# Small values' weights and product between text and image values, small sums on GpSimd, one store on ScalarE's queue

## The diff under test

The weights of the small values are loaded between those of the text values and those of the image values, and their product moves ahead of the turned scores of head group 0, into bank 5 in place of bank 7. All four steps of `values_b` come after those scores, followed at once by `small_sums`; `turn_maxima(1)` now stands ahead of `sum_groups`. ScalarE copies the small values out earlier, and takes the copies of values ahead of the inverse of the sums. The sum of the small exponentials over four keys moves from one reduction on VectorE to two additions on GpSimd. The store of the second piece of the result is issued by ScalarE.

```diff
-            for g in range(2):
-                sp.dma_start(wv[g][:, :, :], wv_d[g]).then_inc(w_v[g], 16)
+            sp.dma_start(wv[0][:, :, :], wv_d[0]).then_inc(w_v[0], 16)
             for g in range(2):
                 sp.dma_start(wvs[:, g, :, :], wvs_d[g]).then_inc(w_vs[g], 16)
+            sp.dma_start(wv[1][:, :, :], wv_d[1]).then_inc(w_v[1], 16)
...
-            for n, (b, cols) in enumerate(RESULTS):
+            for n in (0, 2):
+                b, cols = RESULTS[n]
                 sp.wait_ge(res_done, n + 1)
                 sp.dma_start(out_d[b][:, cols], res[:, b, cols]).then_inc(stored, 16)
...
             pe.wait_ge(small_keys_set, 4)
-            pe.wait_ge(cv_set, 3)
-            pe.wait_ge(w_v[1], 16)
-            values_b((0, 1))
+            for g in range(2):
+                pe.wait_ge(w_vs[g], 16)
+                mm = small_part(g, wvs, vs_at)
+            mm.then_inc(vs_done, 1)
             pe.wait_ge(sub_small, 1)
             pe.wait_ge(sub_2, 1)
             pe.wait_ge(kp_set, 1)
             turned_scores_of(0)
-            values_b((2, 3))
-            pe.wait_ge(sub_2, 2)
-            for g in range(2):
-                pe.wait_ge(w_vs[g], 16)
-                mm = small_part(g, wvs, vs_at)
-            mm.then_inc(vs_done, 1)
+            pe.wait_ge(vs_out, 1)
+            pe.wait_ge(cv_set, 3)
+            pe.wait_ge(w_v[1], 16)
+            values_b((0, 1, 2, 3))
+            pe.wait_ge(sel_set, 2)
+            small_sums()
+            pe.wait_ge(z_row, 2)
+            turn_maxima(1)
             pe.wait_ge(p_exp[0], 2)
             pe.wait_ge(sums_set, 2)
             sum_groups()
-            pe.wait_ge(vs_out, 1)
-            pe.wait_ge(z_row, 2)
-            turn_maxima(1)
-            pe.wait_ge(sel_set, 2)
-            small_sums()
             turned_scores_of(1)
...
             values_out(va_at, 1, slice(64, 128), va_out)
+            act.wait_ge(vs_done, 1)
+            nc.scalar.activation(vs_part[:, :], vs_at, ACT.Copy).then_inc(vs_out, 1)
             act.wait_ge(sub_2, 2)
...
-            act.wait_ge(vs_done, 1)
-            nc.scalar.activation(vs_part[:, :], vs_at, ACT.Copy).then_inc(vs_out, 1)
-            act.wait_ge(z_done, 1)
-            nc.scalar.activation(rz[:, :], sums_at, ACT.Ln).then_inc(z_ln, 1)
-            act.wait_ge(z_ln, 1)
-            nc.scalar.activation(rz[:, :], rz[:, :], ACT.Exp, scale=-1.0).then_inc(z_inv, 1)
             act.wait_ge(vb_done, 1)
             act.wait_ge(va_out, 1)
             values_out(vb_at, 1, slice(0, N_TXT), vb_out)
             values_out(vb_at, 0, slice(64, 128), vb_out)
             act.wait_ge(vb_out, 2)
             values_out(va_at, 0, slice(0, N_TXT), va_out)
+            act.wait_ge(z_done, 1)
+            nc.scalar.activation(rz[:, :], sums_at, ACT.Ln).then_inc(z_ln, 1)
+            act.wait_ge(z_ln, 1)
+            nc.scalar.activation(rz[:, :], rz[:, :], ACT.Exp, scale=-1.0).then_inc(z_inv, 1)
...
+            b, cols = RESULTS[1]
+            act.wait_ge(res_done, 2)
+            act.dma_start(out_d[b][:, cols], res[:, b, cols]).then_inc(stored, 16)
...
-            dve.wait_ge(exp_small, 1)
-            nc.vector.tensor_reduce(all_sets(z_g), sets_by_key(p_small), AX_X, ALU.add).then_inc(sum_small, 1)
...
+            pool.wait_ge(exp_small, 1)
+            by_set = view(p_small[:, 0:], (BLOCK // 2, N_SETS), (B * HP, N_SML // 2), (1, B * HP))
+            pairs = view(half_sums[:, 0:], (2 * B * HP, N_SETS), (B * HP, 2), (1, B * HP))
+            nc.gpsimd.tensor_tensor(pairs, by_set[:, :, 0:2, :], by_set[:, :, 2:4, :], ALU.add).then_inc(pair_sums, 1)
+            pool.wait_ge(pair_sums, 1)
+            nc.gpsimd.tensor_tensor(all_sets(z_g), pairs[:, :, 0, :], pairs[:, :, 1, :], ALU.add).then_inc(sum_small, 1)
             pool.wait_ge(inv_2, 1)
-            pool.wait_ge(exp_small, 1)
```

More of the change, by code:

```diff
@@ L117, in build @@
         z_g = sb("z_g", [128, 2, NC, 2, HP * B])
+        half_sums = sb("half_sums", [128, N_SETS * 2 * B * HP])
         vs_part = sb("vs_part", [128, C])
@@ L146, in build @@
                              "sel_cleared", "sel_set", "cleared", "sums_set"))
-        sum_cleared, spread_set = sem("sum_cleared"), sem("spread_set")
+        sum_cleared, spread_set, pair_sums = sem("sum_cleared"), sem("spread_set"), sem("pair_sums")
         rest_set, turned_set, cv_cleared, cv_set, kp_set, small_keys_set = (
@@ L234, in build @@
         va_at, vb_at, vs_at, sums_at, last_turned, last_heads = (
-            ps[:, 4, 0:C], ps[:, 5, 0:C], ps[:, 7, 0:C], ps[:, 6, 0:S], pair_of(0), ps[:, 6, 0:S])
+            ps[:, 4, 0:C], ps[:, 5, 0:C], ps[:, 5, 0:C], ps[:, 6, 0:S], pair_of(0), ps[:, 6, 0:S])
         def of_group(x, g):
```

## The program it belongs to

```python
h_txt = _sdpa(q, _heads(ehs_txt @ to_k_w), _heads(ehs_txt @ to_v_w))
h_obj = _sdpa(q, _heads(ehs_obj @ to_k_object_w), _heads(ehs_obj @ to_v_object_w))
h_oth = _sdpa(q, _heads(ehs_oth @ to_k_others_w), _heads(ehs_oth @ to_v_others_w))
h_ip = _sdpa(q, _heads(ehs_ip @ to_k_ip_w), _heads(ehs_ip @ to_v_ip_w))
out = _merge(h_txt) + _merge(h_obj) + _merge(h_oth) + _merge(h_ip)
out = out @ to_out_w + to_out_b + residual
```

## The kernel as it stood

| | |
|---|---|
| Time before, median of 3 | 49.56 us (49.05 to 50.52) |
| The profiled execution's own time | 48.41 us |
| Its span, slowest core (core 4) | 46.4 us (cores 45.8 to 46.4) |
| PE busy | 40.2 us (87%) |
| DVE, ACT, POOL busy | 29.2, 20.5, 17.8 us |
| Chain that ended last: PE, DMA, DVE, ACT, SyncE's sequencer | 39, 20, 14, 9, 6% |
| Granted TensorE clock | 0.99 to 1.00 on every core |

### Its profile

One profiled execution on the slowest core, in us unless ns is written; L12 is line 12 of the kernel. 1 busy time (PEld: TensorE's weight loads), 2 busy tenths in 40 slices (PEclk: granted clock), 3 DMA queues, 4 the chain that ended last, 5 costly groups with the idle time before them and its releaser, 6 DMA issues.

```text
span 46.4 us, 1389 instructions; the slowest of 8 cores (45.8 to 46.4 us)
## 1 busy us (share of the span) xinstructions
PE 40.2 (87%) x566; PEld 30.3 (65%) x566; DVE 29.2 (63%) x77; ACT 20.5 (44%) x39; POOL 17.8 (38%) x43
## 2 busy tenths in 40 slices
PE   0999999959969999999999999989969799999300
PEld 0999965619949985749788448428548776786100
DVE  0771505067758979597696999987899990000700
ACT  0820713760000007779025896995899385004000
POOL 4993003994039980410999400000019940000000
PEclk9999999999999999999999999999999999999999
DMA  0199699999999999999999975210000000000062
GB/s 0 20 270 270 46 249 295 308 246 311 335 330 315 349 336 322 318 300 309 353 319 247 231 183 134 84 30 0 0 0 0 0 14 0 0 0 0 0 220 63
DMA packets 3397, 7.89 MB, mean 170 GB/s; under 512 B 384, under 2 KB 1536, under 8 KB 3392
## 3 DMA queue, kind: packets, MB, share of 16 engines
q1 hardware_dynamic: 3312, 7.67, 56.6%
q10 hardware_dynamic: 80, 0.15, 1.4%
HBM read 7.49 MB, written 0.33 MB: 169 GB/s over the span
## 4 chain that ended last, share of the span: by engine, by line
PE 39%; DMA 20%; DVE 14%; ACT 9%; SPq 6%; issue 4%; DVEq 1%
DMA wk<-in_wk 20%; PE ps L414 5%; PE ps L496 4%; ACT pT L624 4%; PE ps L364 4%; PE ps L385 3%; DVE qt L737 3%; PE ps L390 3%; DVE p L741 3%; PE ps L338 3%; PE ps L457 2%; PE ps L450 2%; PE ps L426 2%; ACT pT L691 2%; PE ps L475 2%
## 5 line engine op out<-in xcount | busy, mean ns | idle before, releaser
L330 PE MATMUL ps<-xq,wq 128*128 128x256 f32 (+1 forms) x18 | 5.4, 429 | 0.0
L502 PE MATMUL ps<-zeros 128*128 128x64 bf16 x76 | 4.2, 241 | 1.1 <-DVE zeros L758 1.1
L502 PEld LDWEIGHTS ps<-zeros 128*128 128x128 bf16 x76 | 4.1, 129 | 1.1 <-DVE zeros L758 1.1
L906 POOL TENSOR_TENSOR s<-s,m_g 128x616 f32<-128x616 f32 (+1 forms) x4 | 3.8, 992 | 2.1 <-ACT s L613 2.1
L330 PEld LDWEIGHTS ps<-xq,wq 128*128 128x128 f32 (+1 forms) x18 | 3.3, 208 | 1.6 <-issue 0.9
L914 POOL TENSOR_TENSOR p<-p_small,z_g 128x32 f32<-128x32 f32 x2 | 1.0, 516 | 8.6 <-DVE z_g L840 8.6
L756 DVE COPY wkh<-wk 128x256 f32<-128x256 f32 x8 | 3.4, 468 | 1.3 <-DMA wk<-in_wk 1.2
L353 PE MATMUL ps<-cc,wkh 128*128 128x154 f32 (+1 forms) x24 | 3.6, 299 | 0.6 <-DVE wkh L756 0.6
L646 ACT ACTIVATE kn<-ps 64x154 f32<-64x154 f32 (+1 forms) x2 | 0.5, 265 | 7.7 <-PE ps L364 7.7
L624 ACT ACTIVATE pT<-ps 128x1024 f32<-128x1024 f32 x4 | 3.9, 1018 | 0.0
L353 PEld LDWEIGHTS ps<-cc,wkh 128*128 128x128 f32 (+1 forms) x24 | 3.1, 172 | 1.1 <-issue 1.0
(11 more groups left out here) (103 smaller groups left out, 87.1 us busy)
## 6 DMA issues: line engine op xcount, KB each, us to landing
wks<-in_wks SPq DMA_DIRECT2D x2, 640.0 KB, 10.3
wv<-in_wv SPq DMA_DIRECT2D x2, 640.0 KB, 13.4
wvs<-in_wvs SPq DMA_DIRECT2D x2, 640.0 KB, 16.9
wk<-in_wk SPq DMA_DIRECT2D x4, 256.0 KB, 8.6
xq<-in_xq SPq DMA_DIRECT2D x2, 288.0 KB, 4.7
cc<-in_cc SPq DMA_DIRECT2D x1, 512.0 KB, 7.6
wo<-in_wo SPq DMA_DIRECT2D x2, 160.0 KB
xn<-in_xn SPq DMA_DIRECT2D x1, 320.0 KB, 15.3
```

Of the source, the lines that this page charges most:

```text
L330: mm = nc.tensor.matmul(turned_at(c), wq[rows, k, c * 128:(c + 1) * 128], xq[k][:, 0:T2], start=(k == 0), stop=(k == 1))
L502: nc.tensor.matmul(ps[:, 7, 0:WARM], zeros[:, :], zeros[:, 0:WARM], start=True, stop=True)
L906: nc.gpsimd.tensor_tensor(of_group(s_1[:, n - 2, :, :], g), of_group(s_1[:, n - 2, :, :], g), over_keys(m_g, n, g), ALU.add).then_inc(s_su ...
```

## Measured

The kernel now needs 1.3% less time.

Over 22 executions of each kernel, the changed one took 48.30 us and the one before 48.69 us (medians). In some executions of either kernel a few cores take longer, so the ratio is taken over the undisturbed executions alone; it is 0.9869, 95% interval 0.9829 to 0.9909: about 0.64 us faster (0.0131 x 48.69), well clear of noise, and within 2%. The 49.56 us from which the prediction started was the median of only three of these executions.

The account below looks back on a forecast made before the run. The prediction took a chain of waits through TensorE and VectorE in turn, ending with the queue of stores, as the bound. Gains of 0.1 + 0.4 = 0.5 us from 49.56 us gave 49.05 us, range 48.5 to 49.7.

Parts of the forecast that it names:

- moving the sums to GpSimd shortens nothing: Small sums' logarithm on ScalarE: said to start at 31.28 us, straight after group 0's exponentials end at 31.2; gain nothing.
- The turn ahead of the group sums, 0.1 us: TensorE's turn of the logarithms' row: ready at 32.12 but turned about 32.3; with group sums behind it, 0.1 us sooner.
- the second turned scores: On TensorE, behind the turn and 1.08 us of other work: claimed to start about 0.2 us later.
- VectorE's normalising of the last heads: The step the chain takes on VectorE: claimed not to wait for the second turned scores, leaving a net gain of 0.1 us.
- The store on ScalarE, 0.4 us: End of the kernel: middle store on ScalarE lets the last start one issue of 0.43 us sooner; gain 0.4 us.
- lands after the same 1.8 us: Last store at the kernel's end: claimed to take an unchanged 1.8 us to land after its earlier start.
- The loads, no wait: Last large load, now the image values' weights: said to land at 27.9 us, wanted about 28.7, so no wait.

## Review

### Why the forecast was too small, and its range too high

The prediction was: 0.1 us from turning the log row ahead of the group sums, 0.4 us from the store on ScalarE, nothing from the small sums on GpSimd, no wait from the reordered loads; 49.05 us, range 48.5 to 49.7. Measured: 48.30 against 48.69 us, ratio 0.9869 (0.9829 to 0.9909), about 0.64 us.

**The main cause of the gain is two holds on one instruction, removed together: 0.42 of the 0.66 us that the traces show.** TensorE's turn of the log row (`turn_maxima(1)`, which brings the small groups' logarithms into the queries of head group 1) waited both for the row itself, which VectorE's reduction of the small exponentials delayed, and for the group sums that stood ahead of it in TensorE's list. With the small sums moved to GpSimd in the kernel before and nothing else, the turn did not move (4.03 us after the start of the exponential of `p_2`, ScalarE's last exponential ahead of group 0) and the gain at the result's first addition was 0.00 us. With the rest of the change but the small sums on VectorE the turn came at 3.93: 0.10 us. With both, 3.61: 0.42 us. The other 0.24 us come from the store. The earlier copy on ScalarE has a share in the 0.42 us, as it lets both the row and the group sums be ready sooner; with it and the moved sums, but the old order, the gain was 0.14 us.

**The step that failed: "so moving the sums to GpSimd shortens nothing: the logarithm is held by ScalarE".** The two inputs of the logarithm's start ended 0.05 us apart in the profile before: the reduction at 31.16 us, the exponentials at 31.21. I took the later for the one that counts. It was the earlier one that held: the logarithm started 0.12 us after the reduction's end (31.28), and with the sums put back on VectorE in the changed kernel it again started 0.11 us after it, ScalarE idled 0.21 us for it and the logarithm came 0.32 us later than in the changed kernel. The exponentials on the same engine would have let it start before they ended. An engine's end in the profile is not the earliest start of what follows it: ScalarE, when nothing held it, started the logarithm at 30.96 with the exponentials ending at 31.08, 0.12 us before their end; before, it started 0.07 us after it, and those 0.19 us are the reduction's hold.

Of the 0.32 us by which the logarithm came sooner than in the kernel before, 0.19 came from the sums (3.04 to 2.85 us with the sums moved alone), and 0.13 from ScalarE itself, whose exponentials of group 0 start 0.12 us sooner once the copy of the small values fills the idle time ahead of `p_2`. A copy added there for that purpose alone gave the same 2.72 us. The Trainium skill, page "ScalarE: Activation LUTs", section "What ACT_TABLE_LOAD costs", says that back-to-back activations overlap by about 93 ns. The changed kernel's trace agrees for the exponential of `p_2` and the next one (28.24 + 1.00 to 29.16: 0.08 us); in the kernel before, where ScalarE was idle ahead of `p_2`, the same two did not overlap (28.24 + 1.00 to 29.27: 0.03 us apart).

**The turn ahead of the group sums, 0.1 us:** the size agrees, as 0.10 us was measured with the sums on VectorE. But the order did not earn it by itself: the earlier copy on ScalarE, which the forecast left out, also makes the group sums end sooner. With the sums on GpSimd, that copy and the old order, the turn came at 3.89 us, already 0.14 us sooner than before; the order and the values' work put in front of the turn are worth the rest, 3.89 - 3.61 = 0.28 us. The order alone, without the copy and with the sums on VectorE, was not run. The forecast held that the second turned scores would then start 0.2 us later; they started 0.06 us sooner (4.88 against 4.94), because the turn had moved by 0.42 us, and not 0.1, with the group sums behind it. That VectorE's normalising of the last heads does not wait for them was right: in the kernel that had the turn first but the values in their old places the second turned scores started 0.87 us later, and VectorE's last normalising still came sooner (7.02 us after the start of the exponential of `p_2`, against 7.25).

**The store on ScalarE, 0.4 us: right in its mechanism, too large in size; it gave 0.24 us.** Counted from the first addition of the result, the last store was issued 0.41 us sooner (43.42 - 42.44 = 0.98 us after it, against 44.25 - 42.86 = 1.39), as forecast. With all three stores back on SyncE the end took 3.53 us in place of 3.30. What failed is that the last store "lands after the same 1.8 us": with three issues in a row the DMA engines ran dry before the last piece, 0 GB/s for a slice of 0.075 us; with them close together the bytes leave in one block, the medians of the cores from issue to landing are 1.8 to 2.0 us against 1.7 to 1.8, and SyncE's wait for the last landing was 1.5 us on the slowest core against 1.3. The Trainium skill, page "DMA: Bandwidth & Descriptors", section "Issuing engines are not separate DMA queues", says that issuing on several engines saves only the sequencer's time of issue, as all transfers run on the same 16 DMA engines; the trace agrees: one issue took 0.43 us, and 0.24 us of it were gained.

**The loads, no wait:** right. The image values' weights landed 1.6 us before they were used on the slowest core, and 0.4 us before on the core with least to spare. What the forecast missed is what moving the values' work buys: it is neither a gain by itself nor beside the point. With the sums on GpSimd and the turn first, but the values left in their old places, the kernel took 1.0243 of the time before (1.0114 to 1.0373): TensorE idled 0.97 us ahead of the turn, and the copies of the values came out late. The values' products and the small sums in front of the turn are the filling that makes the early turn affordable.

**The range** missed by 0.2 us because it was hung on 49.56 us, a median of three executions from 49.05 to 50.52, while the profiled one had taken 48.41. Over 22 executions the kernel before stands at 48.69. With the gain as measured, 49.56 us would have given 48.9, inside the range, and 48.69 us with the gain as forecast would have given 48.2; it was the starting point, more than the sum, that put the time outside.

### What to carry to other kernels

When two waits for one instruction end within a tenth of a microsecond of each other, the later end does not say which one holds it: here the one that ended 0.05 us sooner, on another engine, held. Price the change by taking each away and then both, since 0.00 and 0.10 us apart were 0.42 us together. Moving an instruction ahead in an in-order engine needs other work to put into the time that it waits; the kernel that made the move with the values and the small sums left behind it reached its result 0.7 us later. A store on a second queue saves at most the issue time, and less once the pieces share the DMA engines; and a forecast of a time should start from all executions known, the profiled one included, not from a median of three.

### What the runs showed of the hardware that was not expected

Idle time on ScalarE ahead of one exponential moved the start of the next. After the exponential of `p_2` was released by VectorE out of 0.42 us of idle time, the next exponential started 1.03 us behind it, 0.03 us after its end; with a copy running ahead of `p_2`, it started 0.91 us behind it, 0.08 to 0.09 us before its end. It was so on all eight cores of every kernel traced: 1.03 us in the three without a copy there (before, sums on GpSimd alone, turn first), 0.91 us in the four with one, and the filler copy alone switched it. The exponential of `p_2` itself did not start sooner or later for it. It is no rule for every activation: in the kernel before, the exponential at 37.02 us on core 0 came out of 0.94 us of idle time and took 1.03 us, and the next activation still started at 37.94, 0.11 us before its end; and some pairs without idle time do not overlap either (the copy at 27.39 + 0.43 us and the next at 27.85 in the changed kernel). Why the engine behaves so, the runs do not show.

The two additions of the small sums on GpSimd took 0.59 and 0.39 us, 0.98 us in all against 0.80 us of the one reduction on VectorE; it cost nothing, as GpSimd was idle then.
